# Two-layer transformer block: result stores, LayerNorm statistics and first q/k loads moved in the program

**Trace summary.** The page is one execution under the profiler, slowest core; times in us unless marked ns, Lnnn a source line. Parts: engine busy times, 40 slices in busy tenths (PEclk is TensorE's granted clock), DMA queues, the critical chain, the costliest instruction groups (busy, mean ns, idle before and its releaser), DMA issues. The chain is left out here.

```text
span 898.5 us, 23651 instructions
## 1 busy us (share of the span) xinstructions
PE 720.4 (80%) x9473; PEld 384.4 (43%) x9473; DVE 708.2 (79%) x1027; ACT 533.7 (59%) x806; POOL 464.9 (52%) x1195
## 2 busy tenths in 40 slices
PE   3796824999999999965777887764799999999994
PEld 2585611344444444432344444444244444444442
DVE  5679926898999999834799999983888888888861
ACT  2565420777777777844455555551377777777782
POOL 2235662676667666731344444441376656665671
PEclk9999965799999999986889888886589999999996
DMA  6023352122121222000021111112222111111103
GB/s 187 36 100 113 115 185 87 57 57 57 57 57 56 57 57 57 21 2 25 1 87 56 69 70 71 70 71 101 60 57 56 56 57 56 57 57 55 53 10 93
DMA packets 62652, 59.50 MB, mean 66 GB/s; under 512 B 10160, under 2 KB 57808, under 8 KB 62544
## 3 DMA queue, kind: packets, MB, share of 16 engines
q1 hardware_dynamic: 61680, 56.95, 20.0%
q10 hardware_dynamic: 864, 1.05, 0.5%
HBM read 29.92 MB, written 27.26 MB: 64 GB/s over the span
## 5 line engine op out<-in xcount | busy, mean ns | idle before, releaser
L937 DVE TENSOR_REDUCE a_nmax<-a_ring 128x2 f32<-128x1024 f32 (+3 forms) x448 | 393.3, 910 | 50.9 <-PE a_ring L820 45.4
L1016 ACT ACTIVATE a_probs<-a_ring 128x1024 f32<-128x1024 f32 x320 | 325.9, 1022 | 104.2 <-PE a_ring L837 101.3
L1111 POOL TENSOR_SCALAR_AFFINE_SELECT a_probs<-a_probs 128x256 f32<-128x256 f32 (+1 forms) x448 | 190.8, 440 | 128.2 <-ACT a_probs L1016 127.4
L853 PE MATMUL a_ps_o<-a_probs,a_vh 128*25 128x256 f32 (+2 forms) x2560 | 189.4, 388 | 0.0
L808 PE MATMUL a_ring<-kh,qm 48*64 48x512 bf16 (+3 forms) x2048 | 136.3, 322 | 42.6 <-DMA qm<-q_img 20.7
L837 PE MATMUL a_ring<-qm,kh 51*64 51x512 bf16 (+3 forms) x2048 | 135.0, 319 | 7.8 <-DMA qm<-a_nrows 6.3
L837 PEld LDWEIGHTS a_ring<-qm,kh 51*64 51x64 bf16 x2048 | 42.8, 105 | 110.0 <-issue 66.6
L808 PEld LDWEIGHTS a_ring<-kh,qm 48*64 48x64 bf16 x2048 | 53.1, 110 | 82.7 <-ACT a_probs L1016 30.7
L820 PE MATMUL a_ring<-amask,identb 64*64 64x128 bf16 (+2 forms) x1280 | 86.8, 240 | 0.0
L853 PEld LDWEIGHTS a_ps_o<-a_probs,a_vh 128*25 128x25 f32 x2560 | 53.9, 102 | 59.0 <-POOL a_probs L1111 17.6
L1412 ACT ACTIVATE f_act_g<-f_ps_g 128x352 f32<-128x352 f32 x32 | 14.9, 465 | 53.8 <-PE f_ps_u L1291 53.8
(11 more groups left out here) (226 smaller groups left out, 1232.4 us busy)
## 6 DMA issues: line engine op xcount, KB each, us to landing
kh<-k_img SPq DMA_DIRECT2D x128, 96.0 KB, 2.2
qm<-q_img SPq DMA_DIRECT2D x128, 96.0 KB, 2.2
k_img<-c_kp SPq DMA_DIRECT2D x8, 384.0 KB, 2.3
q_img<-c_qp SPq DMA_DIRECT2D x8, 384.0 KB, 3.0
q_img<-f_qp SPq DMA_DIRECT2D x8, 384.0 KB, 2.5
k_img<-f_kp SPq DMA_DIRECT2D x8, 384.0 KB, 2.3
x<-in_x SPq DMA_DIRECT2D x8, 256.0 KB, 7.8
k_img<-c_kp SPq DMA_DIRECT2D x8, 256.0 KB, 2.6
```

The source lines that it names most:

```text
L853: last = nc.tensor.matmul(ps_o[32 * k:32 * k + OW + VW, c0:c1], vh[:, j, 8 * (m // 2 % 2) + 2 * k + m % 2, :], probs[:, m % 2, v, r, c0 + ...
L937: nc.vector.tensor_reduce(out, ins, AX.X, ALU.max, negate=True).then_inc(s["a_reduced"], 1)
L1016: nc.scalar.activation(probs[:, m % 2, v, :, :].rearrange("p r t -> p (r t)"), ring[:, SLOT["b", g], :, :].rearrange("p r t -> p (r t)"), ...
L1111: nc.gpsimd.affine_select(diagonal, diagonal, [[0, diagonal.shape[1]], [1, P]], ALU.is_ge, 0.0, base=0, channel_multiplier=-1).then_inc(s[ ...
```

**Old kernel.**

| what | value |
|---|---|
| time, median of 3 runs (lowest to highest) | 899.92 us (899.12 to 903.66) |
| the profiled execution: its time, its span | 900.55 us, 898.5 us |
| busy, share of the span | PE 80%, DVE 79%, ACT 59%, POOL 52% |
| mean granted TensorE clock | 0.894 |
| granted clock in slices 6 to 8 and 28 to 29 of 40 (tenths) | 6, 5, 7 and 6, 5 |
| DMA | 59.50 MB, mean 66 GB/s over the span |

**Task.**

```python
x  = L0_attn_x                                  # [8, 512, 128] f32
xn = layernorm(x)
x  = x + gated_causal_attention(xn) + receptance_ffn(xn)     # layer 0
xn = layernorm(x)
x  = x + rotary_latent_causal_attention(xn) + fp4_ffn(xn)    # layer 1
return x
```

**Change tried.** The statistics of each sequence (four `bn_stats`) are taken inside the first attention, at the places of `LATE_STATS`, after the sequence has been added to `x`. The constants of the second front (`rot`, `wkv`, `bkv`, `wv`) are loaded in the first front. The q/k loads of the first four quads are issued by the fronts: in layer 0 after the store of q of sequence 5, in layer 1 ahead of the stores of sequence 7; sequence 0 has a store semaphore of its own in layer 0 for this, and layer 1's SyncE waits for each sequence's stores. The second attention stores sequence n at quad 4n+8, the last two at its end, and the last block is gone. `nmax`, `nrest` and `marg` are laid out so that GpSimd's split of the maxima takes four instructions a quad instead of eight.

```diff
-        layer_norm_stats(nc, sem, x, rstd, shift)
+        layer_norm_stats(nc, sem, half, stats, rstd, shift)
...
-        with nc.Block() as blk:
-            @blk.sync
-            def _(sp):
-                stored = sem("stored")
-                for b in range(NB):
-                    sp.dma_start(out[b].rearrange("(t p) d -> p t d", p=P),
-                                 x[:, TT * b:TT * b + TT, :]).then_inc(stored, 16)
-                sp.wait_ge(stored, NB * 16)
...
-                for i in range(NB * TT):
-                    nc.vector.bn_stats(half[:, i, :], x[:, i, :]).then_inc(stats, 1)
...
+def load_quad(sp, m, q_img, k_img, qm, kh, qk_in):
+
+    im, n, h = m % IMAGES, m // 4, 2 * (m % 4)
+    for img, dst in ((k_img, kh), (q_img, qm)):
+        for r in range(2):
+            sp.dma_start(dst[64 * r:64 * r + QKR, im, :, :],
+                         img[n][8 * r + h:8 * r + h + 2].rearrange("a r t -> r a t")).then_inc(qk_in[im], 16)
...
 def layer0_front(...)
...
+                sp.dma_start(rot[:, :, :], a["rot"]).then_inc(s["late_in"], 16)
+                sp.dma_start(wkv[:, :], a["wkv"]).then_inc(s["late_in"], 16)
+                sp.dma_start(bkv[:, :], a["bkv"]).then_inc(s["late_in"], 16)
+                sp.dma_start(wv[:, :], a["wv"]).then_inc(s["late_in"], 16)
                 for n in range(NB + 2):
                     if n < NB:
                         sp.wait_ge(s["k_split"], n + 1)
-                        store_k(sp, k_img, n, kp[:, n % 2, :, :], k_stored[n % 2])
+                        store_k(sp, k_img, n, kp[:, n % 2, :, :], k_stored[stored_by(n)])
+                    if n == NB:
+                        sp.wait_ge(s["consts"], 1)
+                        sp.wait_ge(k_stored[2], STORED)
+                        sp.wait_ge(q_stored[2], STORED)
+                        for m in range(PRELOADED):
+                            load_quad(sp, m, q_img, k_img, qm, kh, qk_in)
...
+LATE_STATS = {(QUADS - 2, 1): 0, (QUADS - 2, 2): 1, (QUADS - 1, 0): 2, (QUADS - 1, 1): 3, (QUADS, 0): 4, (QUADS, 1): 5,
+              (QUADS, 4): 6, (QUADS + 2, 4): 7}
...
 def attention(...)
...
+                def tile_stats(n):
+                    dve.wait_ge(s["x_added"], n + 1)
+                    for i in range(n * TT, n * TT + TT):
+                        nc.vector.bn_stats(half[:, i, :], x[:, i, :]).then_inc(stats, 1)
...
                         if q % 4 == 2 and q >= 6 and t == 4:
                             add_x(q // 4 - 1)
+                        if layer == 0 and (q, t) in LATE_STATS:
+                            tile_stats(LATE_STATS[q, t])
...
-                    for r in range(2):
-                        line.step(nc.gpsimd.tensor_tensor(part(0)[:, r], nm[:, r], one[:, r], ALU.mult))
-                    line.settle()
...
+                    line.step(nc.gpsimd.tensor_tensor(part(0), nm, one, ALU.mult))
+                    line.settle()
+                    line.step(nc.gpsimd.tensor_tensor(nrest[:, :, :], nm, part(0), ALU.subtract))
+                    line.settle()
+                    line.step(nc.gpsimd.tensor_tensor(part(1), nrest[:, :, :], one, ALU.mult))
+                    line.settle()
+                    nc.gpsimd.tensor_tensor(part(2), nrest[:, :, :], part(1), ALU.subtract).then_inc(s["nparts_ready"], 1)
...
+                def store_out(n):
+                    sp.wait_ge(s["x_added"], base["x_added"] + n + 1)
+                    sp.dma_start(out[n].rearrange("(t p) d -> p t d", p=P), x[:, TT * n:TT * n + TT, :]).then_inc(stored, 16)
...
-                for m in range(4):
-                    load_qk(m)
                 place_max(0)
                 for q in range(QUADS):
...
+                    if layer == 1 and q % 4 == 0 and q >= 8:
+                        store_out(q // 4 - 2)
+                if layer == 1:
+                    store_out(NB - 2)
+                    store_out(NB - 1)
+                    sp.wait_ge(stored, NB * 16)
...
 def layer1_front(...)
...
-                sp.dma_start(rot[:, :, :], a["rot"]).then_inc(s["w_in"], 16)
-                sp.dma_start(wkv[:, :], a["wkv"]).then_inc(s["w_in"], 16)
-                sp.dma_start(bkv[:, :], a["bkv"]).then_inc(s["w_in"], 16)
-                sp.dma_start(wv[:, :], a["wv"]).then_inc(s["w_in"], 16)
                 for m in range(NB):
+                    if m == NB - 1:
+                        for i in range(PRELOADED):
+                            load_quad(sp, i, q_img, k_img, qm, kh, qk_in)
                     sp.wait_ge(s["q_split"], m + 1)
                     store_q(sp, q_img, m, qp, s["q_stored"])
                     sp.wait_ge(s["k_split"], m + 1)
                     store_k(sp, k_img, m, kp, s["k_stored"])
+                    if m < NB - 1:
+                        sp.wait_ge(s["q_stored"], (m + 1) * STORED)
+                        sp.wait_ge(s["k_stored"], (m + 1) * STORED)
...
-                act.wait_ge(s["w_in"], 64)
                 normalize_tiles(0)
...
```

More of the change, by code:

```diff
@@ L98, in build @@
         shift = sb("shift", [P, NB * TT])
+        rot = sb("rot", [P, 2, T])
+        wkv, bkv, wv = sb("wkv", [P, LAT]), sb("bkv", [LAT, 1]), sb("wv", [LAT, D])
+        half = sb("half", [P, NB * TT, 6])
         qk_in = [sem(f"qk_in{i}") for i in range(IMAGES)]
@@ L103, in build, with layer_norm_stats @@
         k_img = nc.dram_tensor("k_img", [NB, H, QKR, T], BF16).ap()
+        stats = sem("e_stats")
         layer0_front(nc, sem, a, x, ones, ident, tri, identb, amask, kh, rowb, colb, w0, w1, nlater, gpos, wy, wsc,
-                     v_all, later, q_img, k_img)
+                     v_all, later, q_img, k_img, qm, qk_in, half, rot, wkv, bkv, wv)
         attention(nc, sem, 0, x, qm, kh, ident, identb, amask, w0[:, 3, :], gpos, nlater, v_all, later,
-                  q_img, k_img, ones, qk_in, rowb, signals)
-        layer_norm_stats(nc, sem, x, rstd, shift)
-        layer1_front(nc, sem, a, x, rstd, shift, ident, rowb, colb, w1, wy, v_all, q_img, k_img)
+                  q_img, k_img, ones, qk_in, rowb, signals, half, stats, out)
+        layer_norm_stats(nc, sem, half, stats, rstd, shift)
+        layer1_front(nc, sem, a, x, rstd, shift, ident, rowb, colb, w1, wy, v_all, q_img, k_img, qm, kh, qk_in, rot, wkv, bkv, wv)
         attention(nc, sem, 1, x, qm, kh, ident, identb, amask, w1[:, 4, :], gpos, nlater, v_all, later,
-                  q_img, k_img, ones, qk_in, rowb, signals)
-        with nc.Block() as blk:
-            @blk.sync
-            def _(sp):
-                stored = sem("stored")
-                for b in range(NB):
-                    sp.dma_start(out[b].rearrange("(t p) d -> p t d", p=P),
-                                 x[:, TT * b:TT * b + TT, :]).then_inc(stored, 16)
-                sp.wait_ge(stored, NB * 16)
-def layer_norm_stats(nc, sem, x, rstd, shift):
+                  q_img, k_img, ones, qk_in, rowb, signals, half, stats, out)
+def layer_norm_stats(nc, sem, half, stats, rstd, shift):
     with ExitStack() as c:
-        half = c.enter_context(nc.sbuf_tensor("e_half", [P, NB * TT, 6], F32))
         msum, diff, var, root = [c.enter_context(nc.sbuf_tensor("e_" + k, [P, NB * TT], F32)) for k in ("msum", "diff", "var", "root")]
-        stats, step, var_ready, sqrt_ready = sem("e_stats"), sem("e_step"), sem("e_var_ready"), sem("e_sqrt_ready")
+        step, var_ready, sqrt_ready = sem("e_step"), sem("e_var_ready"), sem("e_sqrt_ready")
         with nc.Block() as blk:
@@ L172, in store_k, with stored_by, stored_count @@
         sp.dma_start(slots[:, at:at + many, :], parts[:, 0:many, :]).then_inc(stored, 16)
-STORED = 16 * 3
+def load_quad(sp, m, q_img, k_img, qm, kh, qk_in):
[4 more added lines that the diff above has]
+                         img[n][8 * r + h:8 * r + h + 2].rearrange("a r t -> r a t")).then_inc(qk_in[im], 16)
+STORED = 16 * 3
+PRELOADED = 4
+LAT = 32
+def stored_by(n):
+    return 2 if n == 0 else n % 2
+def stored_count(n):
+    return 0 if n == 0 else (n - 1) // 2 * STORED
 GROUPS = ((0, 2), (2, 6), (6, 8))
 def layer0_front(nc, sem, a, x, ones, ident, tri, identb, amask, kh, rowb, colb, w0, w1, nlater, gpos, wy, wsc,
-                 v_all, later, q_img, k_img):
+                 v_all, later, q_img, k_img, qm, qk_in, half, rot, wkv, bkv, wv):
     DH = D // 2
@@ L192, in bank @@
             return c.enter_context(nc.psum_tensor("c_" + name, [P, 512], F32))
-        half = sb("half", [P, NB * TT, 6])
         msum, diff, var, root = [sb(k, [P, NB * TT]) for k in ("msum", "diff", "var", "root")]
@@ L224, in layer0_front @@
         s = {k: sem("c_" + k) for k in names}
-        q_stored, k_stored = [[sem(f"c_{k}_stored{e}") for e in range(2)] for k in "qk"]
+        q_stored, k_stored = [[sem(f"c_{k}_stored{e}") for e in range(3)] for k in "qk"]
         x_in = [sem(f"c_x_in{b}") for b in range(NB)]
@@ L242, in _ @@
                         sp.wait_ge(s["k_split"], n + 1)
```

(71 more changed lines are left out.)

7 lines of the change are left out of this document (removed).

**Effect.** The kernel now needs 2.7% less time.

The changed kernel took 877.04 us (median; 875.94 to 878.88) against 901.31 us of the kernel before beside it: ratio 0.9731, 95% interval 0.9708 to 0.9754. Measured again later it was 877.83 us, ratio 0.9733 (0.9720 to 0.9745). All times here are of fast runs; one execution in twelve of the kernel with the shorter split alone, further down, took 1282.55 us and is left out, its cause not known.

A forecast was written before the change was run, and what follows sets the result against it. TensorE and VectorE were taken to share the limit inside the attentions, with the gain at the seams: 5.5 + 5 + 4.3 + 6.8 - 0.5 + 1 = 22 us, giving 878 us, range 872 to 883.5.

The forecast's parts named there:

- The end of the program: After the last addition: with seven of eight stores issued earlier, the 9.4 us tail becomes about 4, a gain of 5.5 us.
- The statistics: Behind the first attention: 6.28 us alone on VectorE, only the last sequence's 0.8 us share stays; 5 us gained.
- The constants: Second front's first normalization waits 5.56 us for them; about 1.2 us stays for TensorE's weight transposes, 4.3 us go.
- The attentions' starts: Both attentions: first matmul can start at the barrier, 6.8 us in all; layer 0's issues delay q stores, minus 0.5.
- The lighter split on GpSimd: Shorter split of the maxima on GpSimd, off the path: may give 1 us.
- The way to 914 us: Both attentions: changed pauses keep TensorE's clock low one more 22.46 us slice, up to 18 us each; slower: chance 0.02.

**Why the predicted time was right, and which of its terms were not.**

The prediction was 878 us, a gain of 22 us; 877.04 and 877.83 us were measured, 24.3 and 23.3 us below the kernel before beside them. The main cause is the one it named: the time came off the seams between the stages, where a barrier had closed one stage and one transfer or one engine held up all others, and not off the attentions, which make up 519 of the 876 us. In the traces the two attentions take 258.3 and 260.5 us instead of 258.8 and 260.8; the four seams give 6.7 us at the end, 9.9 between the first attention and the second front, and 3.5 at the start of each attention. With single parts put back into the changed kernel, each seam is long again: with the eight stores back in a block of their own the kernel took 884.07 us and its tail 9.48 us; with the first q/k loads back at the attentions' starts 883.83 us, with 3.8 and 3.7 us from each attention's first instruction to its first matmul instead of 0.04; with the statistics and constants back 887.77 us, and 10.1 us more in their stretch.

By terms:

- **The end of the program: 5.5 us expected, 6.7 measured.** The mechanism was right, the size off. The prediction gave the one remaining store the times of the last of eight: 0.75 us of issue and 3.1 us until it has landed. But the eight had kept the DMA engines busy for 7.4 us at some 285 GB/s, and the last had waited behind the others. Alone, a store of 256 KB takes 0.38 us of issue, its bytes move in about 1 us, and the span ends 2.3 us behind the issue. So 0.8 of the 3.1 us was queue.
- **The statistics: 5 us expected, 5.2 measured** (from the last addition's end to the second front's first instruction 3.62 us instead of 8.79). 28 of the 32 instructions now run inside the first attention, where VectorE has no maxima left to take; the four of the last sequence take 0.87 us behind the last addition. ScalarE's table load, 1.28 us, now shows by 0.2 us; the prediction had it nearly exposed.
- **The constants: 4.3 us expected, 4.75 measured.** The size was nearly right, the reason for what stays was wrong. The prediction let 1.2 of the 5.56 us of ScalarE's wait remain for TensorE's weight transposes. But the first normalization starts together with them, at 399.03 us, and VectorE's first reduction, which needs the normalized tiles alone, starts 1.7 us later, while the transposes still run. What remains of ScalarE's wait is 0.91 us, and it ends with the barrier.
- **The attentions' starts: 6.8 us expected, less 0.5; 3.5 and 3.5 us measured from stage to first matmul, less 1.2 to 1.5.** The mechanism was right, the price in the first front set too low. SyncE issues sixteen loads, 1.6 MB, ahead of the last two q stores, the first of which it then issues 3.2 us behind the last scaling of q instead of with it, so that both run back to back. From that scaling to the next stage it takes 10.4 us with the loads, 9.2 with the loads back at the attentions' starts, and 9.0 in the kernel before. In the profiled pair this price doesn't show, by luck: there the first front reached its last scaling of q 1.4 us earlier than in the kernel before.
- **The lighter split on GpSimd: 1 us expected, none shown.** Alone, in the kernel before, it took 33 us off GpSimd's busy time and left the time at a ratio of 1.000 (0.9988 to 1.0012), in which 1 us could still hide. The reverse test is less clean: with the long split put back into the changed kernel it took 880.19 us, 2.4 more than the changed kernel. Its trace puts most of that ahead of the first attention, where the split doesn't run: the first scaling of q comes at 51.65 us instead of 49.90. It is as late, at 51.30 and 51.53 us, in the kernels with the stores or the statistics put back, which have the short split. So the late start isn't tied to the split; what the 2.4 us are stays open.
- **The way to 914 us, a clock that stays low for a slice more in each attention, did not come.** The mean granted clock over the attentions was 0.94 and 0.94 before and 0.94 and 0.95 after.

Two items were in no term. In the profiled pair the second front became 1.6 us longer, from 209.8 to 211.4, since the granted clock rose later in it. The kernel with the stores put back runs the same code there in 208.8 us: its granted clock was 0.81 and 1.00 in the first two stretches of 4 us, against 0.50 and 0.56, and the whole difference arises in the front's first 43 us. With the shorter split alone, and the second front's code as it was, the front took 211.0 us. So this is a spread of some 3 us that goes either way and, as far as the runs show, not a cost of the change. The other item is the first front's earlier last scaling of q, 1.4 us, which also occurs without the change: with the shorter split alone, and the first front's code as it was, it came as early (126.80 us), and in the eight traces at 126.6 to 128.8 us. So the close agreement of the sum (22 us against 23 to 24) is partly luck: the end was set too low, the price of the loads and the split too favourably, and the two spreads cancel.

**What to carry to other kernels.**

Look at the seams first: where a barrier divides stages, list what stands alone between the last useful instruction of one and the first of the next, and move what depends on nothing there (loads of constants, first loads, stores of finished parts, statistics of finished parts) into a stretch in which its engine or the DMA has room. Here such gains added up nearly without loss (7.0, 6.8 and 10.7 us when the three parts were put back one by one, 24.3 for the whole), while 33 us less work on GpSimd, which wasn't the limit, gave nothing that showed. When loads are moved ahead, look at what the same engine issues behind them: here the last store before a barrier paid for them with 1.2 to 1.5 us. And read the length of a moved transfer from one that stands alone: behind seven others the store took 0.8 us longer to land.

**What the runs showed of the hardware.**

- A store of 256 KB to HBM in rows of 512 bytes moved at some 285 GB/s, alone and when eight followed each other; the q stores, in rows of 1 KB, moved at some 345 GB/s. Whether the rows make the difference was not tested.
- Sixteen q/k loads of 96 KB, in rows of 1 KB, moved at some 210 GB/s, which is the pace at which SyncE issued them: two in 0.95 us.
- Six stores of 256 KB on the queue of the q/k loads left the attention's length at 260.49 us, against 260.45 without them.
- The same 8 us of code behind the same 4.37 us of idle TensorE ran at a granted clock of 0.5 and 0.56 in one kernel and of 0.81 and 1.0 in another (four matmuls 3.78 against 1.98 us), and the stage of 210 us that they begin was 2.6 us longer in the first.
